# A four-layer graph network: target scores added in PSUM, transposed one-hots on ScalarE, one-hots by single comparisons

## The diff under test

In both attention passes, TensorE fetches the target scores with three matmuls for each step, one for each bfloat16 part, that accumulate in the same PSUM columns (24 matmuls a half group in place of 8); VectorE then copies the sums out where it added three parts. The transposed one-hots are made on ScalarE by two activations, Abs and Relu, at the head of each group, where VectorE made them by one comparison behind step 1. In the one-headed pass, `onehot_b` is made by 8 comparisons of 128x128 where there were 2 of 128x512.

```diff
+                def target_onehots(g, reused):      # ACT
+                    act.wait_ge(*ph.at("dloc_in", 16 * (g + 1)))
+                    if reused:
+                        act.wait_ge(*ph.at("ad_mm", 2 * g))
+                    nc.scalar.activation(onehot_T, dloc_T, ACT.Abs, bias=iota_col[:, 0:1], scale=-1.0).then_inc(ph("far"), 1)
+                    act.wait_ge(*ph.at("far", g + 1))
+                    nc.scalar.activation(onehot_T, onehot_T, ACT.Relu, bias=ones[:, 0:1], scale=-1.0).then_inc(ph("turned"), 1)
...
                 act.wait_ge(*scores)
+                target_onehots(0, False)
...
                     after = 2 if it is not TURNS else LEFT - 1 - b
+                    if after > 0:
+                        target_onehots(g + 1, True)
...
                     for k in range(GROUP):          # PE, targets
-                        done = nc.tensor.matmul(banks[5 + half][:, 64 * k:64 * k + 3 * w], dest_T[:, GROUP * half + k, :],
-                                                parts[:, bass.ds(tile_of[GROUP * half + k], 1), :].rearrange("p o x -> p (o x)"),
-                                                start=True, stop=True)
+                        for a in range(3):
+                            done = nc.tensor.matmul(banks[5 + half][:, 64 * k:64 * k + w], dest_T[:, GROUP * half + k, :],
+                                                    parts[:, bass.ds(tile_of[GROUP * half + k], 1), a * w:(a + 1) * w]
+                                                    .rearrange("p o x -> p (o x)"), start=a == 0, stop=a == 2)
...
-                    for k in (0, 4):                # DVE, block_onehots
-                        nc.vector.tensor_tensor(onehot_b[b][:, k:k + 4, :], iota_row[:, :].unsqueeze(1).broadcast_to([P, 4, P]),
-                                                dloc[:, bass.ds(step + k, 4)].unsqueeze(2).broadcast_to([P, 4, P]),
-                                                ALU.is_equal).then_inc(ph("onehot"), 1)
+                    for k in range(GROUP):
+                        made = nc.vector.tensor_scalar(onehot_b[b][:, k, :], iota_row[:, :], dloc[:, bass.ds(step + k, 1)], None,
+                                                       ALU.is_equal)
+                        if k % 4 == 3:
+                            made.then_inc(ph("onehot"), 1)
...
-                    dve.wait_ge(*ph.at("dloc_in", 16 * (g + 1)))   # DVE, step_maxima
-                    if reused:
-                        dve.wait_ge(*ph.at("ad_mm", 2 * g))
-                    nc.vector.tensor_scalar(onehot_T, dloc_T, iota_col[:, 0:1], None, ALU.is_equal).then_inc(ph("turned"), 1)
...
-                    nc.vector.reduce_sum(ade.rearrange("p (c k) -> p k c", c=w),
-                                         PS[:, 5:7, :].rearrange("p b (k x) -> p (b k) x", x=64)[:, :, 0:3 * w]
-                                         .rearrange("p k (a c) -> p k c a", a=3), X_AXIS).then_inc(ph("ad_sum"), 1)
+                    nc.vector.tensor_copy(ade.rearrange("p (c k) -> p c k", c=w),
+                                          PS[:, 5:7, :].rearrange("p b (k x) -> p x (b k)", x=64)[:, 0:w, :]).then_inc(ph("ad_sum"), 1)
```

More of the change, by code:

```diff
@@ L336, in gnn_four_layers @@
         eight |= {k: STEPS for k in ("mm", "added")}
-        eight |= {k: ROUNDS for k in ("as_tr", "linked", "joined", "back", "turned", "small", "old", "rho", "rho_mm", "rescale",
+        eight |= {k: ROUNDS for k in ("as_tr", "far", "linked", "joined", "back", "turned", "small", "old", "rho", "rho_mm", "rescale",
                                       "own_col", "ad_sum")}
```

## The program it belongs to

```python
a_src = einsum('nhc,hc->nh', h, att_src); a_dst = einsum('nhc,hc->nh', h, att_dst)
e = leaky_relu(a_src[src] + a_dst[dst], 0.2)
m = segment_max(e, dst, n);  e = exp(e - m[dst])
denom = segment_sum(e, dst, n)
out = segment_sum(h[src] * (e / (denom[dst] + 1e-16))[:, :, None], dst, n)
```

## Baseline

| | |
|---|---|
| median of 3 runs | 3503.07 us (3501.37 to 3503.45) |
| the profiled execution: its own time, its span | 3494.76 us, 3492.3 us |
| PE busy (TensorE matmuls) | 2547.1 us (73%), 11066 instructions |
| PEld busy (weight loads, overlap PE) | 1779.9 us (51%) |
| DVE busy (VectorE) | 2358.3 us (68%), 6776 instructions |
| ACT busy (ScalarE) | 1225.0 us (35%), 2705 instructions |
| POOL busy (GpSimd) | 2197.3 us (63%) |

### One profiled run, no edit

How to read it: one execution, slowest core, us unless ns; L and a number is a source line. 1 busy time by engine, 2 the same in 40 slices (tenths; PEclk the granted TensorE clock), 3 DMA queues, 4 the chain that set the end, 5 groups by cost and what they waited for, 6 DMA issues and landing times. The chain is left out here.

```text
span 3492.3 us, 57799 instructions
## 1 busy us (share of the span) xinstructions
PE 2547.1 (73%) x11066; PEld 1779.9 (51%) x11067; DVE 2358.3 (68%) x6776; ACT 1225.0 (35%) x2705; POOL 2197.3 (63%) x2233
## 2 busy tenths in 40 slices
PE   4779999954666664788888888888889636666661
PEld 3456666643444442566665655666666424444441
DVE  8766666545666667666666336777774448888888
ACT  2122222213333334566665243333333423333331
POOL 0067777737777773777777106777771377777764
PEclk8889999977778776999999899999999868778875
DMA  3145555534444452888888213333332044444441
GB/s 88 45 150 173 175 166 171 167 96 121 125 124 125 125 122 54 253 264 259 262 264 257 39 36 98 105 105 104 100 102 24 34 121 129 126 128 126 126 75 37
DMA packets 235582, 453.99 MB, mean 130 GB/s; under 512 B 49949, under 2 KB 149685, under 8 KB 235446
## 3 DMA queue, kind: packets, MB, share of 16 engines
q0 software_dynamic: 99840, 274.68, 29.9%
q1 hardware_dynamic: 135606, 178.02, 15.2%
HBM read 380.24 MB, written 72.28 MB: 130 GB/s over the span
## 5 line engine op out<-in xcount | busy, mean ns | idle before, releaser
L1588 DVE TENSOR_TENSOR acc<-acc,psum 128x256 f32 (+2 forms) x2080 | 877.7, 422 | 401.8 <-PE psum L1110 242.0
L1110 PE MATMUL psum<-G,onehot 128*128 128x256 f32 x2496 | 780.7, 409 | 157.7 <-DVE acc L1588 136.8
L1110 PEld LDWEIGHTS psum<-G,onehot 128*128 128x128 f32 x2496 | 429.6, 192 | 397.6 <-DVE acc L1588 278.7
L685 POOL DMA_INDIRECT G<-table_gcn,srcI x416 | 394.4, 948 | 304.6 <-DVEq L1544 175.0
L685 POOL DMA_INDIRECT G<-table_msg,srcI x416 | 395.7, 951 | 207.9 <-issue 90.8
L685 POOL DMA_INDIRECT G<-table_gate,srcI x416 | 407.2, 979 | 145.0 <-issue 89.8
L1264 PE MATMUL psum<-G,onehot 128*128 128x258 f32 (+1 forms) x576 | 214.7, 520 | 14.5 <-DVE acc L1588 10.8
L1142 PE MATMUL psum<-w_gate,HT 128*128 128x256 f32 x832 | 218.9, 386 | 0.0
L685 POOL DMA_INDIRECT G<-table_heads,srcI x144 | 151.7, 1053 | 93.2 <-DMA table_heads<-H 49.0
L1920 DVE SCALAR_TENSOR_TENSOR G<-H,G 128x256 f32<-128x256 f32 x416 | 175.5, 423 | 44.9 <-DMA G<-table_gate,srcI 19.1
L1369 PE MATMUL psum<-Q,H 128*128 x832 | 202.3, 387 | 3.1 <-DVE G L1983 3.1
(11 more groups left out here) (306 smaller groups left out, 4962.7 us busy)
## 6 DMA issues: line engine op xcount, KB each, us to landing
H<-gate_rows SPq DMA_DIRECT2D x416, 128.0 KB
gate_rows<-HT SPq DMA_DIRECT2D x52, 512.0 KB, 3.4
HT<-dloc_rows SPq DMA_DIRECT2D x52, 512.0 KB, 4.3
gate_rows<-Q SPq DMA_DIRECT2D x46, 512.0 KB, 3.6
HT<-in_edge_attr SPq DMA_DIRECT2D x52, 128.0 KB
G<-table_gcn,srcI POOLq DMA_INDIRECT x416
G<-table_gate,srcI POOLq DMA_INDIRECT x416
G<-table_msg,srcI POOLq DMA_INDIRECT x416
```

The source lines that it names most:

```text
L685: pool.indirect_dma_start(out=places[b][:, k, 0:width], out_offset=None, in_=table, in_offset=bass.IndirectOffsetOnAxis(ap=srcI[:, step:st ...
L1110: nc.tensor.matmul(banks[4 + k % 2][:, 0:D], onehot[:, k, :], G[:, k, 0:D], start=True, stop=True).then_inc(ph("mm"), 1)
L1588: nc.vector.tensor_tensor(acc[:, bass.ds(reg, 1), 0:width], acc[:, bass.ds(reg, 1), 0:width], banks[sums_in[k % len(sums_in)]][:, 0:width] ...
```

## Measured

The edit cost 4.4% of the run time.

The kernel after takes 3658.2 us (median of 4 runs, 3656.0 to 3661.6) against 3503.3 us before (3501.4 to 3505.0): a ratio of 1.0443, with a 95% interval of 1.0426 to 1.0459. It is 155 us slower. The forecast of 3476 us and its range, 3445 to 3510 us, missed it.

A forecast was written before the change was run, and what follows sets the result against it. The VectorE, TensorE and ScalarE chain was taken to bind the eight-headed pass, GpSimd's gathers the one-headed. Gains of about 24 and 3 us summed to 27 us less, 3476 us, range 3445 to 3510 us.

The forecast's parts named there:

- the price of these blocks in both passes: Added target matmuls: 0.4 us a group let through in the eight-headed pass; steps 6 and 7 products held back some 2 us in the one-headed.
- The eight-headed pass would gain 0.9 us a group: Eight-headed pass: VectorE's 1.3 us less, minus 0.4 us of TensorE's added 3.2; about 24 us over the pass.
- VectorE's savings there: Eight-headed pass: the 0.73 us comparison goes and the 0.95 us sum becomes a 0.35 us copy, 1.3 us a group less.
- The one-headed pass would use up its room and end where it did: One-headed pass: chain 2.1 to 2.6 us longer against 2.70 us wait for gathered rows; 0.1 us a group less, 3 us.
- The single comparisons, 0.9 us a group of the one-headed pass: VectorE, one-headed pass: eight single comparisons take 1.75 us where two large ones took 1.29, put at 0.9 us a group more.
- The rival named: Added matmuls stand fully in both chains: 60 us more, 3563 us; chance 0.19 for any slowdown over 0.2%, none separately.

## Review

### Why the prediction was wrong

The main cause of the outcome is the three accumulating matmuls a step where there was one: 48 instead of 16 small matmuls a group, put into TensorE's order in two blocks of 24, in front of the scatter products of steps 6 and 7 that VectorE's adds wait for. With the target matmuls put back to 8 a half group and all the rest of the change kept, the kernel took 3492.9 us against 3658.2. With the 48 matmuls kept and only dealt out behind six steps it took 3519.5 us, where the kernel before took 3495.1 beside it: 24 us of loss in place of 155. It is mostly their bunching, and little their sum, that costs. Added one after the other, the parts of the change make up the loss: the three matmuls with the copy alone 91 us, the single comparisons 21 more, the one-hots on ScalarE 43 more. The last two cost that only beside the blocks; without them, with both kept, the kernel is 8.7 us faster than before. The step of the forecast that failed is the price of these blocks in both passes: 0.4 us a group in the eight-headed pass, where the matmuls with the copy alone cost 2.1, and some 2 us inside the room of the one-headed one, where they cost 1.6 beyond the room.

- **The eight-headed pass would gain 0.9 us a group: wrong.** The forecast counted 3.2 us of added TensorE work a group and let only 0.4 us of it through, because TensorE ran ahead of the adds behind step 5. (Its own row, 8 weight loads in 0.92 us, gives 3.7 us for 32 more.) The pass went from 22.63 to 24.52 us a group. Put into the kernel before, the matmuls with the copy added 2.1 us; taken out of the kernel after, with the sum put back, they took 2.4 us with them. VectorE's work that links the running maxima across steps covers the first block. The second has no cover: VectorE waited 2.87 us for the product of step 7.
- **VectorE's savings there: right in kind, smaller in effect.** The forecast took 1.3 us off VectorE; the copy took 0.42 us for an estimate of 0.35. With 8 target matmuls a half group, so with the comparison moved but the sum kept, the pass gained 0.53 us a group for a 0.73 us comparison; with the blocks of 24 in place, putting that comparison back on VectorE cost the pass nothing (24.52 to 24.56). In the kernel with the matmuls dealt out, which has both savings, it was 0.57 us a group under before.
- **The one-headed pass would use up its room and end where it did: wrong, and the larger part of the loss (110 us).** The forecast set 2.1 to 2.6 us of lengthening against 2.7 us of wait for gathered rows (no term of its sum gives the 0.1 us a group of gain that it put down there). The room was larger, 4.5 us a group by VectorE's wait for the rescaling factor, and still the pass grew by 4.24 us a group: VectorE's wait for products rose by 6.4 us a group (22 to 189 us over the pass), and only 2.4 us of it came back at the rescaling factor. GpSimd now waits for TensorE. Three things were missed or undersized. The two blocks, with the wait in front of the first, stopped VectorE for 4.63 and 2.97 us in the group read, not for 2. ScalarE's part of the change was priced only in the other pass; here it makes the transposed one-hots after 16 row scalings, TensorE waits 1.7 to 2.3 us for them in about two groups of three, and with that work put back on VectorE the kernel took 43 us less (1.63 us a group). And TensorE worked at the lower clock through the blocks.
- **The single comparisons, 0.9 us a group of the one-headed pass: near.** Eight took 1.66 us where two large ones took 1.29, so 0.7 us a group of VectorE's own time. Adding them to a kernel that has the three matmuls cost 0.97 us a group, 21 us in all. With 8 matmuls a half group the pass has room for them: with ScalarE's one-hots they cost 0.14 us.
- **The clock was not in the forecast.** Two blocks of narrow matmuls and the products between them ran at a granted 0.50, where a product took 1.20 us; before it took 0.67 us at a granted 0.96. The Trainium skill (TensorE: Matmul & The Clock Gate, section "Part 1: The HAM clock gate") says that the array has two rates, 1.2 and 2.4 GHz, and that recent activity of the engine decides which one it gets. The trace agrees with the two levels: stretches of the kernel after stand at 0.50 and at 1.00. Through the blocks TensorE was busy 6.82 of 6.90 us and was granted the lower one; with the same number of matmuls made 192 columns wide, the clock of the two passes rose from 0.66 to 0.78 and from 0.74 to 0.83, and the kernel took 31 us less.
- **The rival named came nearest.** The forecast's strongest way to the other side, the full 3.2 us of added matmuls in both chains, was put at 3563 us, with 1 us a group in the one-headed pass and 1.3 in the eight-headed one. It had the cause and the sign. The measured loss, 155 us, was two and a half times its 60 us: 4.24 and 1.89 us a group. Its own terms, 3.2 us less the 1.3 saved, make 1.9 us in the eight-headed pass and not 1.3; that this meets the measured 1.89 is not shown to be more than luck, as the comparison's saving did not show beside the blocks. In the one-headed pass it left out the wait for ScalarE (1.63 us a group), and in both the clock.

What is not settled: how the last 1.3 us a group between the dealt-out kernel (22.88) and the one with 8 matmuls a half group (21.56) divides between TensorE's work, its clock and ScalarE's lateness. Widening the dealt-out matmuls gave 0.30 of it. TensorE's wait for the one-hots is 34.8 us over the pass in the one and 28.9 in the other, so little of the difference can lie in that wait itself; no run here separates the rest.

### What to carry to other kernels

Work that is small by its own time is priced by what stands behind it in the same engine's order: here 24 matmuls that take 2.3 to 3.1 us stop an engine whose buffers of results hold four steps, and dealing them out for two or three steps at a time gave back 131 of 155 us. An engine that seems ahead in the profile before has at most the lead that its result buffers allow, so ask of a block whether it is longer than that lead; no run here varied the number of buffers. When work moves to another engine, look up in each phase what that engine does just before and who will wait for it in place: beside the blocks, the move that was free in the eight-headed pass cost 1.6 us a group in the one-headed one.

### What the runs showed of the hardware

In the blocks of narrow matmuls, each with a weight load, TensorE stood at its lower level: the clock was 0.50 with TensorE busy 6.82 of 6.90 us. With twelve to 96 times as many columns through the same number of matmuls the clock of the passes was higher and the kernel faster (3658.2 to 3625.5 us in blocks, 3519.5 to 3503.0 us dealt out); of two such wide blocks in one group, the first ran at 0.50 and the second at 1.00. The weight loads of 24 matmuls of 192 columns took 2.24 us at a granted 1.00, and those of 23 narrow ones 2.28 us at 0.50, about 0.1 us each. Of two blocks that both stood behind a wait and ran at 0.50, the wide one took longer (3.65 us of weight loads, against 3.05).

A lower mean clock came once without a longer pass. With 8 target matmuls a half group the one-headed pass ran at 0.68 where it was 0.78 before, with groups of 21.56 and 21.42 us; ScalarE's one-hots and the single comparisons differ between the two as well.

VectorE's comparisons slow GpSimd's gathers. Here are gathers of the one-headed pass (900 to 1300 us) in three kernels with 24 target matmuls a half group: with both comparisons as before; with `onehot_b` made by single comparisons; and the kernel after, where the 128x2048 bfloat16 comparison has left VectorE too. The mean in ns stands behind the busy time.

```profile
L685 POOL DMA_INDIRECT G<-table_gat,srcI x93 | 93.6, 1007 | 44.8 <-PE psum L1265 27.8 <-issue 17.1
```

```profile
L685 POOL DMA_INDIRECT G<-table_gat,srcI x85 | 83.2, 979 | 54.4 <-PE psum L1274 41.6 <-issue 12.8
```

```profile
L685 POOL DMA_INDIRECT G<-table_gat,srcI x88 | 84.3, 958 | 57.2 <-PE psum L1277 45.3 <-issue 11.9
```

Over the gathers into all three buffers the means are 1007 to 1023 ns, then 979 to 1005, then 952 to 958. The pace of the groups is not what does it: with 8 matmuls a half group, at nearly the same us a group, they took 1007 to 1040 ns before and 949 to 956 with both comparisons changed. The Trainium skill (GPSIMD Engine Reference, section "1. Specifications") says that GpSimd shares its SBUF interfaces with VectorE and contends with instructions in a two-port mode or with two SBUF inputs. The trace agrees for two inputs: the gathers took less time once the two-input `tensor_tensor` on SBUF was gone. They took less again once the large single-input comparison was gone; in which mode that one ran, no row shows.
